# A decoder's attended rows turned by DMA transposes instead of TensorE

### What does this kernel compute?

```python
def mha(x, mask, Wi, bi, Wo, bo):
    B, T, _ = x.shape
    qkv = x @ Wi.T + bi
    q, k, v = jnp.split(qkv, 3, axis=-1)          # each (B, H, T, HD) after a reshape
    ...
    scores = jnp.einsum('bhqd,bhkd->bhqk', q, k) / math.sqrt(HD)
    scores = scores + mask[None]
    attn = jax.nn.softmax(scores, axis=-1)
    out = jnp.einsum('bhqk,bhkd->bhqd', attn, v)
    out = out.transpose(0, 2, 1, 3).reshape(B, T, D)
    return out @ Wo.T + bo
...
for i in range(L):
    xn = layer_norm(x, ln1_w[i], ln1_b[i])
    x = x + mha(xn, mask, in_proj_w[i], in_proj_b[i], out_proj_w[i], out_proj_b[i])
    xn = layer_norm(x, ln2_w[i], ln2_b[i])
    h = jax.nn.gelu(xn @ ffn1_w[i].T + ffn1_b[i], approximate=False)
    x = x + (h @ ffn2_w[i].T + ffn2_b[i])
```

### What does the change do?

The two turns of `On` on TensorE go, and with them their two PSUM tiles in each round. ScalarE copies `On` in one instruction to f16 (`On16[0]`, which lies in the memory of `OTs` chunks 2 and 3), GpSimd subtracts to make the low half (`On16[1]`), and the sync engine's queue turns each half by one DMA transpose of 128x1024 f16 into `oT`. `attended` now waits for both transposes. The values' bias is no longer added to the turned rows: in each layer TensorE multiplies it by the f32 output weights (two matmuls), and VectorE adds the product to the row of the output projection's bias.

```diff
--- before.py
+++ after.py
+    On16 = [OTs[:, 2 + h, :].bitcast(F16).rearrange("p (k t n) -> p k t n", k=KD, t=TT) for h in range(2)]
...
-    OT_ps, oh, ol = sig("OT_ps", KD), sig("oh", KD), sig("ol", KD)
+    oh, ol, oT_in = sig("oh", 1), sig("ol", 1), sig("oT_in", 2, 16)
+    vo_ps, rows_ready = sig("vo_ps", 1), sig("rows_ready", 1)
...
-        out = f(("V", 0)) + b(("OS", 0, 1, 2, 3)) + f(("V", 1)) + b(("OT", 0)) + a(("T1", 0)) + b(("OT", 1))
+        out = f(("V", 0)) + b(("OS", 0, 1, 2, 3)) + f(("V", 1)) + a(("T1", 0))
...
     @block.sync
...
+        def turn_attended(n):
+
+            sp.wait_ge(OP_ps.sem, OP_ps.after(n - 2))
+            for h, ready in enumerate((oh, ol)):
+                sp.wait_ge(ready.sem, ready.after(n - 1))
+                sp.dma_start_transpose(oT[h].rearrange("p k (t n) -> p (k t) n", t=TT),
+                                       On16[h].rearrange("p k t n -> p (k t n)")).then_inc(oT_in.sem, 16)
+
...
+                if i == 2 * NRAW - 1:
+                    sp.wait_ge(vo_ps.sem, vo_ps.after(l))
...
+            if back:
+                turn_attended(n)
             if front:
                 maximum(n, 2)
...
     @block.tensor
...
-        def attend(n, c):
+        def value_row(n, l):
+
+            pe.wait_ge(raw_in[NRAW - 1].sem, raw_in[NRAW - 1].after(l, 1))
+            pe.wait_ge(o_in.sem, o_in.after(n - 1))
+            for k in range(KD):
+                at = l * KD + k
+                last = pe.matmul(O[:, 0:D], value_cols[:, at:at + 1].to_broadcast([P, P]),
+                                 w_raw[NRAW - 1][:, k * D:(k + 1) * D], start=k == 0, stop=k == KD - 1)
+            last.then_inc(vo_ps.sem, 1)
+
+        def attend(n, c, swap=0, l=None):
 
             if c == 0:
                 pe.wait_ge(v_f.sem, v_f.after(n))
+                if swap == 2:
+                    pe.wait_ge(rows_ready.sem, rows_ready.after(l))
...
-            bank = free_tile(pe, kind, n, "OP", k, ((oh, -1), (ol, -1)))
+            bank = free_tile(pe, kind, n, "OP", k, ((oT_in, -1),))
...
-            if back:
-                pe.wait_ge(on_in.sem, on_in.after(n - 1))
-                turn(kind, n, "OT", 0, OT_ps, On)
+            if swap == 2:
+                value_row(n, l)
...
-            if back:
-                turn(kind, n, "OT", 1, OT_ps, On)
...
     @block.scalar
...
-        def outputs_high(kind, n, k):
-            act.wait_ge(OT_ps.sem, OT_ps.after(n - 1, k + 1))
-            if k == 0:
-                act.wait_ge(OP_ps.sem, OP_ps.after(n - 2))
-            act.activation(oT[0][:, k, :], tile(kind, "OT", k)[:, :], ACT.Identity, bias=value_col(n - 1, k))\
+        def outputs_high(n):
+            act.wait_ge(on_in.sem, on_in.after(n - 1))
+            act.activation(On16[0][:, :, :, :], On[:, :, :].rearrange("p t (k n) -> p k t n", k=KD), ACT.Copy)\
                .then_inc(oh.sem, 1)
...
+            if c == 2:
+                act.wait_ge(oT_in.sem, oT_in.after(n - 1))
             act.activation(OTs[:, c, :], O[:, :], ACT.Copy).then_inc(o_in.sem, 1)
...
             if back:
-                outputs_high(kind, n, 0)
+                outputs_high(n)
...
-            if back:
-                outputs_high(kind, n, 1)
...
     @block.vector
...
             if t == 0:
-                dve.wait_ge(OT_ps.sem, OT_ps.after(n - 2))
+                dve.wait_ge(oh.sem, oh.after(n - 2))
+                dve.wait_ge(ol.sem, ol.after(n - 2))
...
-        def outputs_low(kind, n, k):
-            dve.wait_ge(oh.sem, oh.after(n - 1, k + 1))
-            if k == 0:
-                dve.wait_ge(OP_ps.sem, OP_ps.after(n - 2))
-            dve.scalar_tensor_tensor(oT[1][:, k, :], tile(kind, "OT", k)[:, :], value_col(n - 1, k), oT[0][:, k, :],
-                                     ALU.add, ALU.subtract).then_inc(ol.sem, 1)
+        def value_row(l):
+            dve.wait_ge(vo_ps.sem, vo_ps.after(l))
+            dve.wait_ge(row_in[0].sem, row_in[0].after(l))
+            dve.tensor_tensor(rows[:, 0, :], O[:, 0:D], rows[:, 0, :], ALU.add).then_inc(rows_ready.sem, 1)
...
     @block.gpsimd
...
+        def outputs_low(n):
+            pool.wait_ge(oh.sem, oh.after(n - 1))
+            pool.tensor_tensor(On16[1][:, :, :, :], On[:, :, :].rearrange("p t (k n) -> p k t n", k=KD),
+                               On16[0][:, :, :, :], ALU.subtract).then_inc(ol.sem, 1)
+
...
             if front:
-                for s in range(ST):
-                    past_only(n, 0, s)
+                past_only(n, 0, 0)
+                past_only(n, 0, 1)
+            if back:
+                outputs_low(n)
+            if front:
+                past_only(n, 0, 2)
                 past_only(n, 1, 0)
                 past_only(n, 1, 1)
...
                 if swap == 2:
-                    pool.wait_ge(row_in[0].sem, row_in[0].after(l))
+                    pool.wait_ge(rows_ready.sem, rows_ready.after(l))
```

More of the change, by code:

```diff
@@ L432, in decoder @@
         "T1": [(xf1, 1), (xh1, 1)], "V": [(v_f, 1)], "QK": [(qk_f, 1), (qk_h, 1)], "MT": [(mrow_in, 1)],
-        "OS": [(on_in, 1)], "OT": [(oh, 1), (ol, 1)], "OP": [(xo, 1)], "T2": [(xf2, 1), (xh2, 1)],
+        "OS": [(on_in, 1)], "OP": [(xo, 1)], "T2": [(xf2, 1), (xh2, 1)],
         "H": [(h_f, 1), (h_h, 1)], "Y": [(y_x, 1)],
     }
-    ROUND = {"T1": 1, "QK": 1, "MT0": 1, "MT1": 1, "V": 0, "MT2": 0, "MT3": 0, "OS": -1, "OT": -1, "OP": -1,
+    ROUND = {"T1": 1, "QK": 1, "MT0": 1, "MT1": 1, "V": 0, "MT2": 0, "MT3": 0, "OS": -1, "OP": -1,
              "T2": -1, "H": -1, "Y": -2}
@@ L502, in all_bodies @@
         run(END, n + NG + 1, 1, 0, None)
-    def value_col(n, k):
-        at = n // NG * KD + k
-        return value_cols[:, at:at + 1]
     def group(g, off):
@@ L516, in _ @@
     def _(sp):
-        for s in (*raw_in, ahead_in, *row_in, back_in, *heads_in, *m_in, start.x0_in, start.ctx_in):
+        for s in (*raw_in, ahead_in, *row_in, back_in, *heads_in, *m_in, oT_in, start.x0_in, start.ctx_in):
             sp.sem_inc(s.sem, s.credit())
@@ L635, in _ @@
     def _(pe):
-        for s in (T1_ps, V_ps, QK_ps, M_ps, MT_ps, S_ps, O_ps, OS_ps, OT_ps, OP_ps, T2_ps, H_ps, Y_ps):
+        for s in (T1_ps, V_ps, QK_ps, M_ps, MT_ps, S_ps, O_ps, OS_ps, vo_ps, OP_ps, T2_ps, H_ps, Y_ps):
             pe.sem_inc(s.sem, s.credit())
@@ L815, in body @@
                 turn_maxima(kind, n, n, 2)
-                attend(n, 0)
+                attend(n, 0, swap, l)
                 key_scores(n, 1, 1)
@@ L1122, in _ @@
     def _(dve):
-        for s in (w_lo, qb_ready, ln1_steps, z1, xl1, mx_in, rd_in, on_in, ol, xo, ln2_steps, z2, xl2, y_x, h_l[1],
+        for s in (w_lo, qb_ready, rows_ready, ln1_steps, z1, xl1, mx_in, rd_in, on_in, xo, ln2_steps, z2, xl2, y_x, h_l[1],
                   *start.stats_in, start.rooted, start.zf, start.z1):
@@ L1239, in body @@
                 maxima(n, 2, 1)
-            if back:
-                outputs_low(kind, n, 0)
+            if swap == 2:
+                value_row(l)
             if front:
@@ L1247, in body @@
                 low(0, n + 1, 0, xh1, xf1, xl1)
-            if back:
-                outputs_low(kind, n, 1)
             if tail:
@@ L1325, in _ @@
     def _(pool):
-        for s in (past, qk_l, h_l[0], xb1, xb2, start.mix):
+        for s in (past, ol, qk_l, h_l[0], xb1, xb2, start.mix):
             pool.sem_inc(s.sem, s.credit())
```

### What does the profiler show before the change?

The page is one execution under the profiler, slowest core; times in us unless marked ns, Lnnn a source line. Parts: engine busy times, 40 slices in busy tenths (PEclk is TensorE's granted clock), DMA queues, the critical chain, the costliest instruction groups (busy, mean ns, idle before and its releaser), DMA issues. The chain is left out here.

```text
span 3447.1 us, 76259 instructions
## 1 busy us (share of the span) xinstructions
PE 3245.4 (94%) x29568; PEld 2154.2 (62%) x29568; DVE 2649.3 (77%) x5237; ACT 2298.7 (67%) x3540; POOL 1649.7 (48%) x1612
## 2 busy tenths in 40 slices
PE   5899999999999999999987996999999999999998
PEld 2566665666656666566654654566666666666665
DVE  4777777777777777777676987898888888888867
ACT  4677777777777777777755675666666666666665
POOL 2354453534445444444545543654445444444475
PEclk8899999999999999999998998999999999999999
DMA  3110111101111011100112211100000000000001
GB/s 118 37 39 29 42 49 37 38 30 41 42 44 36 32 42 40 46 29 29 38 39 62 75 57 69 53 25 15 27 1 27 1 27 1 27 1 27 1 13 37
DMA packets 104485, 122.87 MB, mean 36 GB/s; under 512 B 20320, under 2 KB 92256, under 8 KB 101984
## 3 DMA queue, kind: packets, MB, share of 16 engines
q1 hardware_dynamic: 104128, 118.00, 10.5%
HBM read 49.35 MB, written 8.39 MB: 17 GB/s over the span
## 5 line engine op out<-in xcount | busy, mean ns | idle before, releaser
L2836 POOL TENSOR_TENSOR e_hT<-e_h,e_hT 128x512 f16<-128x512 f32 x512 | 613.1, 1199 | 602.4 <-ACT e_hT L2585 578.8
L1335 POOL TENSOR_SCALAR_AFFINE_SELECT PR<-PR 128x512 f32<-128x512 f32 (+1 forms) x384 | 307.3, 804 | 833.3 <-ACT PR L1002 831.4
L2579 ACT ACTIVATE e_h<-e_h,e_b 128x512 f32<-128x512 f32 x512 | 365.4, 714 | 417.4 <-DVE e_h L2665 417.4
L1214 DVE TENSOR_REDUCE mx<-maxima_pair 128x4 f16<-128x1024 f32 (+1 forms) x384 | 469.2, 1222 | 212.7 <-PE maxima_pair L694 212.5
L93 PE MATMUL bank<-xT,w_half 128*128 128x512 f16 x2400 | 567.2, 387 | 5.7 <-DVE xT L1157 4.2
L1002 ACT ACTIVATE PR<-scores_pair 128x1024 f32<-128x1024 f32 x384 | 391.5, 1020 | 100.9 <-PE scores_pair L706 100.4
L93 PEld LDWEIGHTS bank<-xT,w_half 128*128 128x128 f16 x2400 | 227.4, 99 | 272.1 <-issue 30.6
L2523 PE MATMUL bank<-VS,e_hT 128*128 128x256 f16 x3072 | 389.7, 273 | 6.2 <-DVE VS L2628 4.8
L2523 PE MATMUL bank<-e_w,e_hT 128*128 128x256 f16 x3072 | 388.7, 273 | 4.5 <-POOL e_hT L2836 4.2
L93 PE MATMUL bank<-w_half,hT 128*128 128x256 f16 x3072 | 364.1, 276 | 8.0 <-ACT oT L957 5.8
L2523 PEld LDWEIGHTS bank<-VS,e_hT 128*128 128x128 f16 x3072 | 300.6, 98 | 113.1 <-DVE VS L2628 5.3
(11 more groups left out here) (215 smaller groups left out, 6316.2 us busy)
## 6 DMA issues: line engine op xcount, KB each, us to landing
QS<-QK SPq DMA_DIRECT2D x240, 128.0 KB, 2.1
KS<-QK SPq DMA_DIRECT2D x192, 128.0 KB, 2.1
PR<-in_expert_weights SPq DMA_DIRECT2D x16, 1024.0 KB, 5.0
stage<-in_weights SPq DMA_DIRECT2D x48, 256.0 KB, 3.4
xT<-in_x SPq DMA_DIRECT2D x8, 512.0 KB, 3.9
xT_f<-xT SPq DMA_DIRECT2D x8, 512.0 KB, 3.7
stage<-xT_f SPq DMA_DIRECT2D x4, 1024.0 KB, 5.6
out<-stage SPq DMA_DIRECT2D x8, 512.0 KB, 3.3
```

What stands on the lines that cost most here:

```text
L1214: dve.tensor_reduce(out, src, AX.X, ALU.max, negate=True).then_inc(mx_in.sem, 1)
L1335: pool.affine_select(blocks, blocks, [[0, x], [1, P]], base=0, channel_multiplier=-1, compare_op=ALU.is_ge, fill=nothing).then_inc(past.se ...
L2579: act.activation(h32[r % 2][:, j, :], h32[r % 2][:, j, :], ACT.Gelu, bias=b1[:, e, m:m + 1], scale=1.0 / WS)\
L2836: pool.tensor_tensor(hT[r % 2][1][:, f, part], h32[r % 2][:, j, :], hT[r % 2][0][:, f, part], ALU.subtract)\
```

### How fast was the old version?

| what | us |
|---|---|
| median of 3 runs | 3443.47 (3439.18 to 4211.68) |
| span of the profiled execution | 3447.1 |
| TensorE busy, share of the span | 3245.4 (94%) |
| VectorE busy | 2649.3 (77%) |
| ScalarE busy | 2298.7 (67%) |
| GpSimd busy | 1649.7 (48%) |
| decoder (rounds), about | 100 to 1784 |

### What was predicted before the run?

TensorE was taken to bound the decoder's rounds (1623.7 of 1684 us busy). A 3.5 us wait less 0.7 taken back, 2.8 times 32, adds 90 us, less 29 saved: 60 us slower, about 3505 us, range 3425 to 3680.

### What happened to the run time?

New time over old: 1.0099, so slower.

The changed kernel took 3477.51 us (median of 4 runs, 3473.94 to 3481.7) against 3445.05 us before; the ratio is 1.0099, with a 95% interval from 1.0086 to 1.0112. So it is 1% slower. One of the four runs before was a slow one, 4211.68 us; the median counts it and the ratio leaves it out. The profiled executions differ by 25.1 us: 3472.2 against 3447.1.

The account below looks back on a forecast made before the run.

Parts of the forecast that it names:

- TensorE bounds the decoder and the removed turns save 0.5 us each: Decoder rounds: TensorE busy 1623.7 of 1684 us; 64 turns of 0.51 us removed save 33 us, less about 4.
- a longer chain takes more than that back: From division to projection, via copy, subtraction and transpose: 90 us more over 32 rounds, against 29 us saved.
- The links ahead of the transpose: Between division and low half's transpose: ScalarE's copy about 1.0 us, then GpSimd's subtraction 2.3 us, ending at 1138.4.
- The transpose's own time: Low half's DMA transpose on the sync queue: estimated 4 to 5 us with issue, behind the high half's, landing about 1143.
- forecast wait of 3.5 us: TensorE at attended(0): arrives at 1139.5, transpose lands about 1143, so it stands still some 3.5 us a round.
- idle time elsewhere would take back 0.7 us a round: Other waits in each decoder round may absorb 0.7 of TensorE's 3.5 us standstill, leaving 2.8 us.
- the bias products, VectorE and the masks don't matter: Bias products cost about 4 us; VectorE, losing two 0.75 us subtractions, isn't the limit; masks, 2.3 us later, stay ahead.

### Why the prediction had the direction right and the size too large

The forecast was 3505 us, 60 us slower, within a range of 3425 to 3680; measured were 3477.51, 32 us slower. The main cause is TensorE's wait for the turned rows: its matmuls at the output projection stood still for 45.8 us in all, where the turns that the change took from it had cost 0.92 us a round, 29 us.

- **That TensorE bounds the decoder and the removed turns save 0.5 us each: right.** In a common round the work in front of the projection starts 0.92 us sooner without the two turns, 29 us in 32 rounds; the forecast put 33 less 4 for the bias products. With the changed kernel's projection moved behind attention and two tiles of scores, so that a common round has no wait, the round took 51.63 us in place of 52.44 and the kernel 3425.41 us, 0.6% less than before the change. That is near what the turns are worth; the same move without the change was not run.
- **That a longer chain takes more than that back: right, and it is the main cause.** The chain is ScalarE's copy of the divided rows to f16, GpSimd's subtraction, the low half's transpose. TensorE stands at the projection for 1.41 us in a common round, waiting for that transpose. The same kernel with this one reader put behind 2.05 us of other work in TensorE's order lost the waits (the matmuls' from 45.8 us down to 5.0) and 52 us of time.
- **The links ahead of the transpose: right within 0.1 us.** From the last divided row to the finished low half the forecast had 4.6 us, measured 4.49: copy 1.05, subtraction 2.13 for the 2.3 forecast. GpSimd's part of it is what turns the change from even to slower: with the same subtraction on VectorE (1.23 us) the kernel took 3442.39 us, 0.9996 of the one before (0.9985 to 1.0007). With the second transpose fed by the high half, so that it waited for no subtraction and the low half stayed out of the result, the wait in a common round fell from 1.41 to 0.62 us and the kernel took 3454.27. The Trainium skill, "GPSIMD Engine Reference", section 3.1, measures an f32 `tensor_tensor` of 2048 elements at 1.96 times VectorE's time; here, for 1024 elements of f32 less f16 into f16, it is 1.73 times (2.13 by 1.23), so the trace agrees in kind.
- **The transpose's own time: this is the step that failed.** It had no row, and the estimate was 4 to 5 us from the finished low half, with its issue and behind the high half's; the sum took 4.6. In the common round it was 2.80 us to TensorE's start (from issue to landing the median of all 64 is 2.8). Those 1.8 us too many, in 32 rounds, are 58 us. They are most of the step from a forecast wait of 3.5 us to the measured 1.41; the low half was also ready 0.1 us sooner and TensorE at the projection 0.2 us later than forecast. The high half's transfer was no obstacle either, since its packets had ended before the low half's began. A transpose of 256 KB and a plain copy of 128 KB differ by 0.7 us here (2.8 and 2.1); of the transpose's 2.8 us the moving of bytes takes about 1.
- **That idle time elsewhere would take back 0.7 us a round: wrong.** The mean of 1.9 us a round was read as if every round had it. The common rounds had next to none: in the one laid beside that of the changed kernel TensorE was idle for 0.23 us of 52.45, with no gap over 0.13. The idle time stands in the rounds where a layer's weights change. So in a common round the account is plain: 0.92 us saved, 1.58 us later from the norm's turn to the projection, 0.66 us lost (52.44 to 53.10).
- **Not foreseen: transposes that land late.** In five rounds TensorE started at the projection only 3.2 to 5.3 us after GpSimd's end. Those rounds and three behind them, in which the granted clock was lower for a while, make 16.5 of the decoder's 28.5 us. Over the whole decoder the granted clock of the profiled executions was 0.98 before and after, so a lower clock is no net cause. By luck, then, an unforeseen term made up for a part of the one that was too large.
- **That the bias products, VectorE and the masks don't matter: right.** The kernel before with the bias row as the one thing changed took 3442.47 us, 0.9997 of its time; the products cost 0.87 us in each of the three later rounds that have them. VectorE, given the subtraction back, still held nothing up that shows in the time (3442.39 us). GpSimd's masks came later and held TensorE up for 0.2 us in all between 200 and 1700 us.

### What carries over to other kernels?

When work leaves the engine that sets the time, count what its result then passes through, link by link, against the reader's place in that engine's order; here 0.92 us were saved and the result came 1.41 us too late, through three engines and a queue. The cheapest cure here was the reader's place: the same change with the projection behind 2.05 us of other work is 0.6% faster than before instead of 1% slower. And an engine that is idle half the time is not free when its instruction is a link of the chain: its time for one instruction counts there, not its busy share.

### What did the runs show of the hardware that was not expected?

**A transpose by the DMA engines is near the price of a copy.** Two views of the DMA traffic of the changed kernel, 40 slices each: above, the common round from the first issue to the release (4.93 us), below, the round with the longest wait (7.44 us).

```profile
DMA  0000000000899999980000000005999999920000
GB/s 0 0 0 0 0 0 0 0 0 17 195 289 295 291 282 291 297 161 11 0 0 0 0 0 0 0 0 133 278 295 291 287 289 293 227 36 0 0 0 0
DMA packets 2112, 0.52 MB, mean 106 GB/s; under 512 B 2112, under 2 KB 2112, under 8 KB 2112
```

```profile
DMA  0000002999990000009999000000003993000000
GB/s 0 0 0 0 0 0 66 277 292 288 292 190 6 0 0 0 0 4 290 270 208 8 0 0 0 0 6 8 10 10 69 285 289 86 0 0 0 0 0 0
...
q8 instruction: 1, 0.02, 1.3%
q14 instruction: 1, 0.01, 0.3%
```

In the common round each transpose moves its 256 KB in one burst of about 1 us at 280 to 297 GB/s; more than a microsecond passes before the first packet. From issue to landing, 256 KB in 2.8 us are 94 GB/s. The Trainium skill, "DMA: Bandwidth & Descriptors", section "Latency and other measured facts", gives a DMA transpose 261 GB/s where the middle dimension isn't contiguous and some 350 to 400 where it is; the bursts here, taken by themselves, lie between.

**A burst can stop half way.** In the lower view the low half's packets come in two pieces with about 1.6 us of next to nothing between them. The packet of instruction queue q8 starts with the first piece, at 1100.22, and takes 1.57 us, well into the gap; that of q14 comes at 1103.04, at the end of the second piece. Of the five late rounds, four have such a packet between GpSimd's end and the release (in the fifth the first transpose held the issuer for 2.41 us and the second was issued 0.3 us late), and of the twelve common ones none has. But the last round but one has one as well, and its low half landed in the usual time, 2.75 us after GpSimd's end. The two come together in the trace; whether one is the cause of the other was not tested. The row of that round:

```profile
1096.87 2.13 POOL L1370 TENSOR_TENSOR OTs<-On,OTs 128x1024 f16<-128x1024 f32 x1 [3.17 <-ACT OTs L975]
...
1104.31 2.37 PE L93 MATMUL bank<-w_half,oT 128*128 128x256 f16 x12 [3.92 <-DMA oT<-OTs]
```

**Behind a long wait the clock can be lower.** Behind that wait of 3.92 us the same twelve matmuls take 2.37 us in place of 1.48, and the granted clock of the stretch is lower. The windows behind six waits (3.92, 1.99, 3.29, 2.24, 1.41 and, in the decoder's last round, 3.31 us in this order; the column behind POOL is the granted clock):

```profile
1104.31:1108.00 3.69, 3.69 (x33) 2.47 (x37) 0.69 (x1) 0.00 (x0) 0.00 (x0) 0.56 0.00 0
1212.71:1216.40 3.69, 3.69 (x40) 2.48 (x44) 1.30 (x2) 0.00 (x0) 0.00 (x0) 0.67 0.01 2
1547.54:1551.20 3.66, 3.66 (x37) 2.46 (x41) 0.69 (x1) 0.00 (x0) 0.00 (x0) 0.63 0.00 0
327.23:330.90 3.67, 3.67 (x59) 2.66 (x60) 1.05 (x2) 0.65 (x2) 0.00 (x0) 1.00 0.00 0
714.63:718.30 3.67, 3.67 (x59) 2.66 (x60) 1.64 (x3) 1.12 (x3) 0.00 (x0) 1.00 0.02 4
...
1812.97:1816.60 3.63, 3.63 (x34) 3.25 (x35) 1.38 (x2) 0.00 (x0) 0.00 (x0) 1.00 0.18 56
```

Behind the first three the clock is mostly at the lower of its two levels, 1.2 GHz; behind the last three it stays at 2.4 GHz. The rounds that follow the first three are 54.7 us long where a common one is 53.1, with the same wait of 1.4 us at their end: 1.6 us more each. The length of the wait alone doesn't order them, as 1.99 us was followed by the lower level and 2.24 and 3.31 us were not. Over the whole decoder this is no net loss that can be seen: the granted clock from the first projection to the last is 0.98 in the profiled executions of both kernels.
